# Expert layers: two units' routing weights spread by two 64-row matmuls on half arrays

## The chip, the cores and the metric

The kernel runs on one core of a Trainium2 chip. The metric is the device time of one launch in microseconds (us). The engines are named as the profile names them: PE is TensorE's matmuls, PEld its weight loads, DVE is VectorE, ACT is ScalarE, POOL is GpSimd, SP is SyncE.

## The reference, cut to what matters

The program is a chain of eleven layers over 2 x 1024 tokens of 128 channels. Four of them are mixture-of-experts layers: the GEGLU layer twice and the SwiGLU layer twice.

```python
# GEGLU layer, 15 experts, top 3, and one shared expert twice as wide
comb = jnp.zeros((T, E), xt.dtype).at[jnp.arange(T)[:, None], topk_idx].add(topk_w)
h = jnp.einsum('td,efd->etf', xt, fc1_w) + fc1_b[:, None, :]
xh, g = (h[..., :F], h[..., F:])
a = jax.nn.gelu(g, approximate=False) * xh * geglu_mult[:, None, :]
yexp = jnp.einsum('etf,edf->etd', a, fc2_w) + fc2_b[:, None, :]
y = jnp.einsum('etd,te->td', yexp, comb)
...
return (y + ys).reshape(s, b, d)        # ys: the shared expert

# SwiGLU layer, 32 experts of width 64, top 6, and one shared expert of width 128
hmid = jax.nn.silu(gate) * up
y = jnp.einsum('tei,ehi->teh', hmid, down_proj)
out = jnp.einsum('teh,te->th', y, combine) + shared_out

# each is used as
x = x + 0.5 * _L1_ffn_ref(_layernorm(x, axis=-1), ...)
```

So the hidden values of an expert are multiplied, token by token, by that expert's routing weight; the shared expert has the weight 1, and with the factor of the residual 0.5.

## The kernel before

All four layers are calls of `experts_ffn` (L858). Every token goes through every expert. The experts are cut into units of 128 hidden channels: GEGLU has U = 17 units (15 experts and a shared one of two units), SwiGLU also 17 (two experts side by side in each of 16 units, and the shared one). The 2048 tokens are NG = 4 groups of 512 columns. So a layer is ALL = 68 steps i, with group g = i // 17 and unit u = i % 17, and the four layers together are 272 steps.

Numbers are carried in two parts, a rounded one (fp32r, "high") and the rest ("low"). A step of PE is ten matmuls of 512 columns, each with 128 x 128 weights:

- `project_gate` and `project_up` (L983, L998; the matmuls are at L978, L979, L980), three each;
- `spread_comb` (L1004, matmul at L1013), one: it spreads the routing weights. `comb` holds the routing weights with the tokens as columns: its rows 0 to 63 are the rounded weights of up to 64 columns of the weight table, its rows 64 to 127 the rests of the same. `pick[:, u, :]` holds ones in the rows of unit u, so that the product has the routing weight of the unit, high and low summed, in each of 128 partitions. It goes to one of two PSUM banks, `comb_ps[i % 2]`, and may start when `hide(i - 2)` has read that bank;
- `project_down` (L1016; L1031, L1032, L1034), three, with a lag of three steps. The first one of a GEGLU group adds two bias matmuls at L1027.

The order of PE is written out by hand: in round i come `spread_comb(i - 1)`, `project_gate(i)`, `project_up(i)`, `project_down(i - 3)`, and at three rounds of a layer `turn_comb(g)` (L962, transposes at L970), which turns the routing table of the next group.

DVE does for each step `multiply(i)` (L1217 or L1220: up times the activated gate) and `hide(i)` (L1230 or L1233: that product times the spread weights from PSUM). ACT does the activation of the gate (L1096) and rounds the hidden values (L1103), POOL takes their rest (L925).

At the start of a layer the first two steps' gate and up projections run while DVE ranks the experts. Then a chain goes from engine to engine: DVE `weigh(0)` (L1196) writes two copies of the routing weights into the token-major table `tok`, PE turns it (L970), ACT rounds it into `comb` (L1088), DVE `leave_comb_low(0)` (L1203) overwrites rows 64 to 127 with the rests, and PE runs `spread_comb(0)` (L1013). In the first call of each kind DVE also writes `pick` between the two (L1296). The shared units have their own columns in the table, set to 0.5 by a memset (L1284).

Of the kernel before, what the change touches and what calls it, by code (L numbers as in the profile page):

```python
# [24 lines left out]
P = 128  # L25
# [751 lines left out]
PART = P // 2  # L777


class Experts:  # L780
# [6 lines left out]
    def __init__(self, tag, experts, top, halves, shared_units, func, biased):  # L787
        self.tag, self.experts, self.top, self.halves = tag, experts, top, halves
        self.units = experts // halves + shared_units
        self.columns = self.units * halves  # L790
# [67 lines left out]
def experts_ffn(k, ew, load_next=None):  # L858
# [29 lines left out]
    with ExitStack() as ctx:  # L888
# [10 lines left out]
        tok = s("comb_tok", [P, NT, 2, PART])  # L899
        unused = s("unused", [P, 2])  # L900
        either = s("either", [P, PART])
# [37 lines left out]
        def _(pe):  # L939
# [64 lines left out]
            def spread_comb(i):  # L1004
                g, u = divmod(i, U)
                if u == 0:
                    pe.wait_ge(comb_low.sem, comb_low.at(g + 1))
                if i == 0 and new:
                    pe.wait_ge(w_set.sem, w_set.at(1))
                if i >= 2:  # L1010

                    pe.wait_ge(weighted.sem, weighted.at(i - 1))
                nc.tensor.matmul(comb_ps[i % 2], pick[:, u, :], comb[:, group_of(g)], start=True,  # L1013
                                 stop=True).then_inc(comb_done.sem, 1)
# [137 lines left out]
        def _(dve):  # L1152
# [40 lines left out]
            def weigh(g):  # L1193
                ts = slice(g * GT, (g + 1) * GT)
                for part in range(2):
# [27 lines left out]
            def hide(i):  # L1223
                nc.vector.drain()

                dve.wait_ge(comb_done.sem, comb_done.at(i + 1))
                if i >= HB:
                    dve.wait_ge(hidden.sem, hidden.at(i - HB + 1))
                if m.biased:
                    ins = nc.vector.scalar_tensor_tensor(hid[:, i % HB, :], prod[:, i % 2, :], small[:, i % U, 2:3],  # L1230
                                                         comb_ps[i % 2], op0=ALU.mult, op1=ALU.mult)
                else:
                    ins = nc.vector.tensor_tensor(hid[:, i % HB, :], prod[:, i % 2, :], comb_ps[i % 2], ALU.mult)  # L1233
# [13 lines left out]
            if new:  # L1247
                nc.vector.tensor_tensor(either[:], k.ident[:, 0:PART], k.ident[:, PART:P], ALU.add)
# [35 lines left out]
            nc.vector.memset(tok[:, :, :, E:C], 0.5)  # L1284
# [5 lines left out]
            if new:  # L1290
# [5 lines left out]
                nc.vector.tensor_copy(pick[:].rearrange("p u (h f) -> p (u h) f", h=m.halves),  # L1296
# [38 lines left out]
    for sig in (gate_done, up_done, comb_done, gated, product, weighted, rounded, hidden, down):  # L1335
# [1834 lines left out]
def lay_out(inputs):  # L3170
# [21 lines left out]
    d["geglu_down_bias"] = np.concatenate([down_bias, down_bias])  # L3192
# [68 lines left out]
```

## Time and profile before

| | |
|---|---|
| median of 3 runs | 2503.75 us (2501.33 to 2503.94) |
| the profiled execution | 2503.85 us |
| its span, first to last instruction | 2502.1 us |
| PE busy | 2042.6 us (82%), 11750 matmuls |
| PEld busy | 1625.5 us (65%) |
| DVE busy | 1768.6 us (71%) |
| ACT busy | 1272.0 us (51%) |
| POOL busy | 1177.2 us (47%) |
| mean granted TensorE clock | 0.912 of full speed |
| the four expert layers | about 917 to 1100, 1165 to 1344, 1355 to 1531 and 1694 to 1870 us |

The expert layers are some 710 us of the span. The layers follow each other and each needs all of the one before, so what one of them gains or loses passes to the end. In a timeline row the first number is the start in us, the second the time from the start of the first to the end of the last instruction of the row, and x4 says that the row holds four. Matmuls are pipelined: one starts before the one ahead of it has ended, so the distance of two starts is what a matmul costs in a stream.

### The profile page before, as it was taken

Reading aid. Unit: us, or ns where it says so; the run is one execution under the profiler, and the core shown is the slowest. Engines: PE = TensorE matmul, PEld = TensorE weight load, DVE = VectorE, ACT = ScalarE, POOL = GpSimd, SP = SyncE. Lnnn points to the kernel's source line nnn. Section 1 sums busy time; section 2 is a strip of 40 time slices with the busy share of each in tenths; the row PEclk is TensorE's granted clock in tenths of the full one; section 3 lists DMA queues with packets and bytes.
Section 4 is the critical chain, followed back from the end, with each engine's and each line's share of the span. In section 5 each row is a group of like instructions: output and inputs, shape, how many; then the busy total and the mean of one; then the engine's idle time right before and its main releaser. Section 6 shows DMA issues by size and latency. Waiting matters only on the chain. (4 is left out here: it accounts for less than half of the span.)

```text
span 2502.1 us, 39069 instructions
## 1 busy us (share of the span) xinstructions
PE 2042.6 (82%) x11750; PEld 1625.5 (65%) x11775; DVE 1768.6 (71%) x4657; ACT 1272.0 (51%) x2389; POOL 1177.2 (47%) x1051
## 2 busy tenths in 40 slices
PE   4888859994888869976997998988983579999745
PEld 3666656663666658854886885667872468888634
DVE  4999953447999967657766765667667668787575
ACT  3666646653666645543555553335542257776321
POOL 3777751002776746531554653003541388887013
PEclk9999989996999979987997998998996789999978
DMA  3000000000000000001000000000000000000000
GB/s 110 1 0 0 0 15 1 0 0 0 1 0 0 0 1 1 1 5 54 1 1 1 1 1 27 1 6 4 1 1 0 1 10 4 5 6 0 19 0 17
DMA packets 16203, 18.64 MB, mean 7 GB/s; under 512 B 2208, under 2 KB 14048, under 8 KB 16096
## 3 DMA queue, kind: packets, MB, share of 16 engines
q1 hardware_dynamic: 16096, 17.35, 2.3%
q8 instruction: 50, 0.82, 0.1%
q14 instruction: 57, 0.47, 0.1%
HBM read 16.30 MB, written 1.05 MB: 7 GB/s over the span
## 5 line engine op out<-in xcount | busy, mean ns | idle before, releaser
L925 POOL TENSOR_TENSOR unit_hid_low<-unit_hid,unit_hid_high 128x512 fp32r<-128x512 f32 x272 | 351.6, 1293 | 329.9 <-ACT unit_hid_high L1103 329.3
L722 DVE SCALAR_TENSOR_TENSOR pk_chosen<-bank,pk_least,pk_sums 128x1024 f32<-128x1024 f32 x256 | 325.3, 1277 | 43.1 <-ACT pk_sums L620 26.0
L620 ACT COPY pk_sums<-bank 128x1024 f32<-128x1024 f32 x256 | 258.6, 1016 | 179.9 <-PE bank L506 174.8
L506 PE MATMUL bank<-pk_pick,pk_sim_both 128*128 128x512 f32 x512 | 197.3, 469 | 103.7 <-DVE pk_chosen L722 103.0
L425 POOL TENSOR_TENSOR pk_chosen<-pk_chosen 128x1024 f32<-128x1024 f32 x96 | 226.7, 2377 | 7.6 <-DVE pk_chosen L722 7.6
L978 PE MATMUL bank<-unit_x_high,units_high 128*128 128x512 f32 x544 | 219.2, 403 | 0.0
L979 PE MATMUL bank<-unit_x_low,units_high 128*128 128x512 f32 x544 | 218.5, 402 | 0.0
L980 PE MATMUL bank<-unit_x_high,units_low 128*128 128x512 f32 x544 | 217.8, 400 | 0.0
L1103 ACT CAST unit_hid_high<-unit_hid 128x512 fp32r<-128x512 f32 x272 | 167.2, 615 | 43.9 <-DVE unit_hid L1230 24.3
L506 PEld LDWEIGHTS bank<-pk_pick,pk_sim_both 128*128 128x128 f32 x512 | 82.5, 201 | 157.4 <-DVE pk_chosen L722 147.4
L513 PE MATMUL bank<-ident,pk_chosen 128*128 128x128 f32 x1280 | 175.0, 283 | 1.3 <-DVE pk_chosen L722 1.3
L513 PEld LDWEIGHTS bank<-ident,pk_chosen 128*128 128x128 f32 x1280 | 157.9, 146 | 23.9 <-issue 2.2
L1096 ACT ACTIVATE unit_gact<-bank,units_small 128x512 f32<-128x512 f32 x136 | 93.5, 689 | 124.3 <-PE bank L980 123.3
L1096 ACT ACTIVATE unit_gact<-bank 128x512 f32<-128x512 f32 x136 | 81.2, 599 | 128.4 <-PE bank L980 128.3
L1217 DVE SCALAR_TENSOR_TENSOR unit_prod<-bank,units_small,unit_gact 128x512 f32<-128x512 f32 x136 | 102.0, 750 | 62.4 <-ACT unit_gact L1096 60.2
L1220 DVE TENSOR_TENSOR unit_prod<-bank,unit_gact 128x512 f32<-128x512 f32 x136 | 93.9, 690 | 65.0 <-PE bank L980 62.1
L2670 POOL TENSOR_TENSOR dh_la<-dh_la_tok,causal 128x1024 fp32r<-128x1024 f32 x64 | 120.1, 1897 | 4.6
L1230 DVE SCALAR_TENSOR_TENSOR unit_hid<-unit_prod,units_small,bank 128x512 f32<-128x512 f32 x136 | 101.8, 748 | 29.0 <-PE bank L1013 24.3
L980 PEld LDWEIGHTS bank<-unit_x_high,units_low 128*128 128x128 f32 x544 | 105.3, 194 | 24.2
L979 PEld LDWEIGHTS bank<-unit_x_low,units_high 128*128 128x128 f32 x544 | 105.3, 194 | 24.0
L978 PEld LDWEIGHTS bank<-unit_x_high,units_high 128*128 128x128 f32 x544 | 105.6, 194 | 23.5
L1013 PE MATMUL bank<-unit_comb,units_pick 128*128 128x512 f32 x272 | 109.5, 405 | 7.1 <-DVE unit_comb L1203 7.1
(387 smaller groups left out, 5158.9 us busy)
## 6 DMA issues: line engine op xcount, KB each, us to landing
raw<-in_geglu_units SPq DMA_DIRECT2D x3, 774.0 KB, 7.5
raw<-in_swiglu_units SPq DMA_DIRECT2D x3, 768.0 KB, 7.6
dh_w_next<-in_de_w SPq DMA_DIRECT2D x8, 192.0 KB, 2.3
out_x<-x_res SPq DMA_DIRECT2D x1, 1024.0 KB, 5.1
raw<-in_geglu_units SPq DMA_DIRECT2D x1, 967.5 KB, 11.1
raw<-in_swiglu_units SPq DMA_DIRECT2D x1, 960.0 KB, 11.2
pk_down<-in_pk_downT SPq DMA_DIRECT2D x1, 512.0 KB, 5.2
pk_up<-in_pk_up SPq DMA_DIRECT2D x1, 512.0 KB, 6.5
```

What stands on the lines that cost most here:

```text
L425: nc.gpsimd.tensor_tensor(chosen[:, 2 * c, :], chosen[:, 2 * c, :], chosen[:, 2 * c + 1, :], ALU.add).then_inc(paired.sem, 1)
L506: ins = nc.tensor.matmul(sums_ps[:, 2 * b + e, :], both[:, odd, h, :], pk.pick[:, e * PK_K // 2:(e + 1) * PK_K // 2, :].rearrange("p i j - ...
L513: ins = nc.tensor.matmul(comb_ps[j // 4][:, (j % 4) * P:(j % 4 + 1) * P], chosen[:, h, j * P:(j + 1) * P], k.ident[:], start=(first and j ...
L620: nc.scalar.copy(sums_sb[:, b, :].rearrange("p (e n) -> p e n", e=2), sums_ps[:, 2 * b:2 * b + 2, :]).then_inc(sums_out.sem, 1)
L722: nc.vector.scalar_tensor_tensor(chosen[:, h, :].rearrange("p (e n) -> p e n", e=2), sums_ps[:, 2 * b:2 * b + 2, :], least2[:, odd, h:h + ...
L925: nc.gpsimd.tensor_tensor(hid_low[:, i % HB, :], hid[:, i % HB, :], hid_high[:, i % HB, :].bitcast(FP32), ALU.subtract).then_inc(hidden.se ...
L978: nc.tensor.matmul(to, w_hi, x_high[:, tokens], start=True, stop=False)
L979: nc.tensor.matmul(to, w_hi, x_low[:, tokens], start=False, stop=False)
L980: return nc.tensor.matmul(to, w_lo, x_high[:, tokens], start=False, stop=True)
L1096: nc.scalar.activation(gact[:, i % 2, :], gate_ps[i % 2], m.func, bias=b).then_inc(gated.sem, 1)
L1103: nc.scalar.copy(hid_high[:, i % HB, :], hid[:, i % HB, :]).then_inc(rounded.sem, 1)
L2670: ins = nc.gpsimd.tensor_tensor(la[:, q % 2, i, :, :, :].rearrange("p t h n -> p (t h) n"), la_tok[:, i, :, :].rearrange("p t h -> p (t h) ...
```

## The change

- The table has 32 rows per part in place of 64, and four parts in place of two: rows 0 to 31 rounded weights, 32 to 63 their rests, 64 to 95 rounded weights again, 96 to 127 rests again. So each half of `comb`, of 64 rows, holds the whole table.
- `spread_comb` runs for even units alone. It issues two matmuls of 64 rows: the first from rows 0 to 63 for unit u into `comb_ps[0]`, the second from rows 64 to 127 for unit u + 1 into `comb_ps[1]`. Both need both banks free, so it waits for `hide(i - 1)`.
- The last unit of each group, a shared one, takes no spread; its `hide` is a multiplication by 0.5 (and by its factor in GEGLU) with no PSUM operand.
- `weigh` writes four copies, `leave_comb_low` works on two strips of 32 rows, and `pick` has one unit less to fill. SwiGLU's memset of 0.5 goes; GEGLU's stays.

```diff
-PART = P // 2
+PART = P // 4
...
-        self.columns = self.units * halves
+        self.columns = (self.units - 1) * halves
...
-        tok = s("comb_tok", [P, NT, 2, PART])
+        tok = s("comb_tok", [P, NT, 4, PART])
...
             def spread_comb(i):
                 g, u = divmod(i, U)
+                if u % 2 or u == U - 1:
+                    return
...
-                if i >= 2:
-
-                    pe.wait_ge(weighted.sem, weighted.at(i - 1))
-                nc.tensor.matmul(comb_ps[i % 2], pick[:, u, :], comb[:, group_of(g)], start=True,
-                                 stop=True).then_inc(comb_done.sem, 1)
+                if i >= 1:
+
+                    pe.wait_ge(weighted.sem, weighted.at(i))
+                for half in range(2):
+                    own = slice(half * 2 * PART, (half + 1) * 2 * PART)
+                    nc.tensor.matmul(comb_ps[half], pick[own, u + half, :], comb[own, group_of(g)], start=True,
+                                     stop=True).then_inc(comb_done.sem, 1)
...
-                for part in range(2):
+                for part in range(4):
                     ins = nc.vector.tensor_tensor(tok[:, ts, part, 0:E], lg[:, ts, :], over(r[:, ts], GT), ALU.mult)
...
-                rest = comb[PART:P, group_of(g)]
-                nc.vector.tensor_tensor(rest, comb_t_ps[PART:P, :], rest.bitcast(FP32),
-                                        ALU.subtract).then_inc(comb_low.sem, 1)
+                for half in range(2):
+                    own = slice((2 * half + 1) * PART, (2 * half + 2) * PART)
+                    rest = comb[own, group_of(g)]
+                    ins = nc.vector.tensor_tensor(rest, comb_t_ps[own, :], rest.bitcast(FP32), ALU.subtract)
+                ins.then_inc(comb_low.sem, 1)
...
             def hide(i):
+                g, u = divmod(i, U)
                 nc.vector.drain()
-
-                dve.wait_ge(comb_done.sem, comb_done.at(i + 1))
+                if u < U - 1:
+
+                    dve.wait_ge(comb_done.sem, comb_done.at((U - 1) * g + u + 1))
                 if i >= HB:
                     dve.wait_ge(hidden.sem, hidden.at(i - HB + 1))
-                if m.biased:
...
+                if u == U - 1:
+                    ins = nc.vector.tensor_scalar(hid[:, i % HB, :], prod[:, i % 2, :], small[:, u, 2:3] if m.biased else 1.0,
+                                                  0.5, ALU.mult, ALU.mult)
+                elif m.biased:
...
-                nc.vector.tensor_tensor(either[:], k.ident[:, 0:PART], k.ident[:, PART:P], ALU.add)
+                nc.vector.tensor_tensor(both[:], k.ident[:, 0:2 * PART], k.ident[:, 2 * PART:P], ALU.add)
+                nc.vector.drain()
+                nc.vector.tensor_tensor(either[:], both[:, 0:PART], both[:, PART:2 * PART], ALU.add)
...
-            nc.vector.memset(tok[:, :, :, E:C], 0.5)
+            if C > E:
+                nc.vector.memset(tok[:, :, :, E:C], 0.5)
...
-                nc.vector.tensor_copy(pick[:].rearrange("p u (h f) -> p (u h) f", h=m.halves),
+                nc.vector.tensor_copy(pick[:, 0:U - 1, :].rearrange("p u (h f) -> p (u h) f", h=m.halves),
```

## Rows read from the trace of the kernel before

**Rows 1.** A layer's steady stretch: busy time, PEclk is granted clock.

```profile
core 0: us, PE busy (x) PEld busy (x) DVE busy (x) ACT busy (x) POOL busy (x), PEclk, DMA share, GB/s
1181.10:1342.00 160.90, 160.76 (x699) 129.02 (x699) 111.97 (x190) 84.76 (x140) 87.44 (x68) 1.00 0.00 1
```

**Rows 2.** PE's timeline in the stream of the first layer.

```profile
1066.83 0.40 PE L1034 MATMUL bank<-unit_hid_low,units_high 128*128 128x512 f32 x1
1067.06 0.40 PE L1013 MATMUL bank<-unit_comb,units_pick 128*128 128x512 f32 x1
1067.29 0.40 PE L978 MATMUL bank<-unit_x_high,units_high 128*128 128x512 f32 x1
...
1069.40 0.40 PE L1013 MATMUL bank<-unit_comb,units_pick 128*128 128x512 f32 x1
```

**Rows 3.** PE's timeline in the last attention: full arrays, half-column pairs, full arrays.

```profile
2050.73 0.39 PE L2794 MATMUL bank<-dh_qs,dh_states 128*128 128x128 f32 x2
2051.05 0.33 PE L2801 MATMUL bank<-dh_pr,dh_v 128*64 128x128 f32 x2
...
2051.76 0.39 PE L2801 MATMUL bank<-dh_pr,dh_v 128*64 128x128 f32 x4
2051.87 0.28 PE L2801 MATMUL bank<-dh_pr,dh_v 128*64 128x128 f32 x2
2052.08 0.33 PE L2754 MATMUL bank<-ident,dh_k 128*128 128x128 f32 x1
```

**Rows 4.** PE's timeline in the first attention: full arrays of 512 columns, then quarter-column fours.

```profile
396.73 1.02 PE L1473 MATMUL bank<-fv_qx,fv_kf 128*128 128x512 f32 x2
397.16 0.59 PE L1473 MATMUL bank<-fv_qx,fv_kf 128*128 128x512 f32 x1
397.68 0.32 PE L1482 MATMUL bank<-fv_qx,fv_state 128*32 128x128 f32 x4
```

**Rows 5.** The same attention, PE and weight loads: quarter columns, then full arrays.

```profile
394.22 0.29 PE L1491 MATMUL bank<-fv_prod,fv_val 128*32 128x128 f32 x4
394.44 0.38 PE L1438 MATMUL bank<-fv_xt,fv_qkw 128*128 128x128 f32 x1
394.65 0.50 PE L1438 MATMUL bank<-fv_xt,fv_qkw 128*128 128x128 f32 x3
394.44 0.30 PEld L1438 LDWEIGHTS bank<-fv_xt,fv_qkw 128*128 128x128 f32 x2 [0.20 <-issue]
```

**Rows 6.** PE's timeline in the feed-forward layer: eight matmuls of 128 rows, four of 96.

```profile
1931.15 1.60 PE L2386 MATMUL bank<-f_down,f_ht 128*128 128x128 f32 x12 [1.14 <-ACT f_ht L2418]
```

**Rows 7.** DVE at the start of the first and the third expert layer.

```profile
929.73 1.37 DVE L1196 TENSOR_TENSOR unit_comb_tok<-unit_logits,unit_recip 128x60 f32<-128x60 f32 x2
931.52 2.41 DVE L1296 CAST units_pick<-unit_either 128x2176 fp32r<-128x2176 f32 x1
1369.50 0.49 DVE L1196 TENSOR_TENSOR unit_comb_tok<-unit_logits,unit_recip 128x128 f32<-128x128 f32 x2
1369.91 1.29 DVE L1296 CAST units_pick<-unit_either 128x2176 fp32r<-128x2176 f32 x1
```

**Rows 8.** The start of the second expert layer, DVE and PE.

```profile
1178.68 0.35 DVE L1196 TENSOR_TENSOR unit_comb_tok<-unit_logits,unit_recip 128x60 f32<-128x60 f32 x2
1180.41 0.69 DVE L1203 TENSOR_TENSOR unit_comb<-bank,unit_comb 64x512 fp32r<-64x512 f32 x1 [1.37 <-ACT unit_comb L1088]
1181.16 0.73 PE L1013 MATMUL bank<-unit_comb,units_pick 128*128 128x512 f32 x2 [1.40 <-DVE unit_comb L1203]
```

**Rows 9.** Steps 21 to 23 of the first layer, on DVE and PE.

```profile
989.43 0.75 DVE L1230 SCALAR_TENSOR_TENSOR unit_hid<-unit_prod,units_small,bank 128x512 f32<-128x512 f32 x1 [0.16 <-issue]
990.61 0.40 PE L1013 MATMUL bank<-unit_comb,units_pick 128*128 128x512 f32 x1
```

**Rows 10.** The last step of the first layer, on PE, DVE and PE.

```profile
1095.06 0.40 PE L1013 MATMUL bank<-unit_comb,units_pick 128*128 128x512 f32 x1
1095.57 0.75 DVE L1230 SCALAR_TENSOR_TENSOR unit_hid<-unit_prod,units_small,bank 128x512 f32<-128x512 f32 x1 [0.16 <-PE bank L1013]
1098.37 0.50 PE L1034 MATMUL bank<-unit_hid_low,units_high 128*128 128x512 f32 x1 [0.62 <-POOL unit_hid_low L925]
```

More of the change, by code:

```diff
@@ L898, in experts_ffn @@
         st, r = s("stat", [P, NT]), s("recip", [P, NT])
-        tok = s("comb_tok", [P, NT, 2, PART])
+        tok = s("comb_tok", [P, NT, 4, PART])
         unused = s("unused", [P, 2])
-        either = s("either", [P, PART])
+        either, both = s("either", [P, PART]), s("both", [P, 2 * PART])
         block = ctx.enter_context(nc.Block())
@@ L1223, in hide @@
             def hide(i):
+                g, u = divmod(i, U)
                 nc.vector.drain()
-                dve.wait_ge(comb_done.sem, comb_done.at(i + 1))
+                if u < U - 1:
+                    dve.wait_ge(comb_done.sem, comb_done.at((U - 1) * g + u + 1))
                 if i >= HB:
                     dve.wait_ge(hidden.sem, hidden.at(i - HB + 1))
-                if m.biased:
-                    ins = nc.vector.scalar_tensor_tensor(hid[:, i % HB, :], prod[:, i % 2, :], small[:, i % U, 2:3],
-                                                         comb_ps[i % 2], op0=ALU.mult, op1=ALU.mult)
+                if u == U - 1:
+                    ins = nc.vector.tensor_scalar(hid[:, i % HB, :], prod[:, i % 2, :], small[:, u, 2:3] if m.biased else 1.0,
+                                                  0.5, ALU.mult, ALU.mult)
+                elif m.biased:
+                    ins = nc.vector.scalar_tensor_tensor(hid[:, i % HB, :], prod[:, i % 2, :], small[:, u, 2:3],
+                                                         comb_ps[u % 2], op0=ALU.mult, op1=ALU.mult)
                 else:
-                    ins = nc.vector.tensor_tensor(hid[:, i % HB, :], prod[:, i % 2, :], comb_ps[i % 2], ALU.mult)
+                    ins = nc.vector.tensor_tensor(hid[:, i % HB, :], prod[:, i % 2, :], comb_ps[u % 2], ALU.mult)
                 ins.then_inc(weighted.sem, 1)
@@ L1334, in experts_ffn @@
     w_set.passed(1 * new)
-    for sig in (gate_done, up_done, comb_done, gated, product, weighted, rounded, hidden, down):
+    comb_done.passed(ALL - NG)
+    for sig in (gate_done, up_done, gated, product, weighted, rounded, hidden, down):
         sig.passed(ALL)
@@ L3191, in lay_out @@
     down_bias[:15], down_bias[15] = f["L1_ffn_fc2_b"], f["L1_ffn_s_fc2_b"]
-    d["geglu_down_bias"] = np.concatenate([down_bias, down_bias])
+    d["geglu_down_bias"] = np.concatenate([down_bias, down_bias, np.zeros((2 * PART, P), np.float32)])
     gu = f["L2_ffn_gate_up_proj"].reshape(16, 2, 2, 64, P)
```

## Prediction

> **What bounds the kernel now.** I read the page's busy shares first, then the stretches of the expert layers, since only they are changed. In the steady part of a layer PE is busy for 160.76 of 160.90 us at the full granted clock (2.4 GHz), DVE for 112, ACT for 85, POOL for 87 [rows 1]. So PE alone sets the time there. The timeline gives the price of one of its matmuls: L1034, L1013 and L978 start 0.23 us apart, and from one spread to the next are 2.34 us, ten matmuls [rows 2]. A record lasts 0.40 us, but the next one starts under it; only the distance of the starts counts. Spreads are 272 of these, 272 x 0.23 = 63 us. At the start of a layer PE is not the bound: L1013 stood 1.40 us waiting for DVE's `leave_comb_low` [rows 8]. At its end it waits for POOL [rows 10].
>
> **What two half-array matmuls cost in a stream of full ones.** This is the whole question. Step by step:
>
> (a) Do the two run at once? No matmul of 64 rows is in the trace. The nearest are matmuls on half and quarter arrays cut by columns. Four of 32 columns lie within 0.32 us, and the record of one lasts 0.30, so the four start within 0.02 us [rows 4]. Pairs of 64 columns follow each other every 0.11 us (2051.76 to 2051.87), which is what one full matmul of that length takes (L2794: two in 0.39, one in 0.28) [rows 3]. So array parts do work side by side. I take a pair at the price of one, 0.23 us; the bounds are 0.23 and 0.46.
>
> (b) What does going from the full array to parts of it cost? L2794 starts at 0.11 us distance; its last start is 2050.85, so the next would come at 2050.96. The first pair starts at 2051.05: 0.09 late. Back again: the last pair starts at 2051.87, the full L2754 at 2052.08, 0.21 later in place of 0.11: 0.10 [rows 3]. For 512 columns the same: L1473 has 0.43 from start to start and L1482 comes 0.52 after the last, 0.09 late [rows 4]. It doesn't grow with the length, so I read it as the array running empty.
>
> (c) The weights. In the stream they are loaded under the matmul ahead and cost nothing. Behind a change they aren't: the load of L1438 starts with its matmul at 394.44, and the first matmul's record is 0.38 where the later ones have 0.50 - 2 x 0.11 = 0.28 [rows 5]. So 0.10 us for weights of 128 columns. For 64 columns it is half of that (0.33 against 0.28, rows 3), so it goes by columns. The half-array matmuls here have 128 columns of weights: 0.10 again, for both at once.
>
> (d) A change of mode thus costs 0.09 + 0.10 = 0.19, and each pair needs two, one in and one out, since a pair stands alone among full matmuls. A pair costs 0.23 + 0.38 = 0.61 us; it replaces two full spreads, 0.46. **Plus 0.15 us per pair.** There are 8 pairs in a group, 4 groups, 4 layers: 128. Of these 124 stand in a full stream: 18.6 us. The first of each layer comes when PE is empty anyway; it pays one change and saves one matmul, about 0.
>
> What could make (b) and (c) not hold: rows aren't columns. One row speaks for that. Twelve matmuls, four of them with 96 rows, took 1.60 us, that is (1.60 - 0.38) / 11 = 0.11 each, no price for the change of height [rows 6]. But a matmul of 96 rows starting at row 0 can run as a full array with idle rows; two halves with sums of their own can't. I take the price of the columns, and zero as the other end.
>
> The Trainium skill, page "TensorEngine Tiling (Array Packing)", section "Tiling Modes", says that changing the tiling mode, as against the tile, drains the TensorE. By this rule alone, with rows as with columns, the switch is paid here. Its figures aren't needed, as the trace has its own. The trace agrees for columns, by the 0.09 of rows 3.
>
> **The last unit** takes no spread: one matmul of 0.23 less in each of 16 groups. In 12 of them it is in the stream: -2.8 us. In the fourth group of a layer the spread of step 67 isn't what PE lacks; the chain there runs from the up projection over `multiply`, `hide`, ACT and POOL to L1034, which waits. `hide` started at 1095.57 behind the spread and took 0.75 [rows 10]. After the change it starts some 0.1 earlier and reads no PSUM. A copy of one SBUF tensor, L1296, made 2176 columns in 1.29 us, some 0.3 for 512 [rows 7]; with a fixed part I take 0.45, so 0.4 saved per layer, -1.6 us (bounds -0.4 and -2).
>
> **The start of a layer** is a chain, and DVE is in it twice. Two more copies in `weigh(0)`: two took 0.35 us in the second layer, 0.49 in the third (taken for the fourth too), and 1.37 in the first, where POOL was at work beside it [rows 7, 8]. A second pair costs about 0.28, 0.42, 0.42 and 1.0. `leave_comb_low` becomes two operations; the old one, of the same 512 columns, takes 0.69 [rows 8], and fewer rows make a DVE operation no shorter, so 0.65 more per layer, 2.6. `pick` has 2048 columns for 2176, at 2.41 us 0.14 less in the first layer [rows 7]; in the third it is hidden by ACT. SwiGLU's small memset goes, -0.1 in two layers. Sum: 2.1 + 2.6 - 0.3 = +4.4 us, bounds 3 and 6. The second `either` addition lies in DVE's wait for the standard deviation: nothing.
>
> **What is hidden.** The other 12 `leave_comb_low` cost DVE 0.69 more each, the other `weigh` 0.3 to 1: DVE has 49 us free in a stretch of 161 [rows 1]. The new wait is `weighted.at(i)`, one step tighter. Queued behind it on PE are the pair and then all projections. Where DVE is latest, behind the add of a finished group, `hide(22)` ends at 989.43 + 0.75 = 990.18 and the next pair would start at 990.61 [rows 9]: met, by 0.4 us. In the first layer's crowded rounds it may fail a few times: 0 to 4 us, I take 0.
>
> **Sum** against the profiled execution's 2503.85 us (its span of 2502.1 and 1.75 around it, which the change doesn't touch; 0.1 above the median): + 18.6 - 2.8 - 1.6 + 4.4 = + 18.6, so 2522.4. I give 2522 us. With the bounds of the small terms and 0.12 to 0.20 per pair the likeliest case has 2513 to 2535.
>
> **The rivals.**
>
> 1. *Row halves cost no change of mode.* Then a pair saves 0.23: 128 x 0.23 = 29.5, and with the other terms (-2.8 - 1.6 + 4.4 = 0) 2474. For: rows 6, and that a row half leaves the columns, and so the way the moving data enters, as they are. Against: rows 3 to 5, thrice the same price. The deciding point is the distance from L1034 to the pair: 0.23 or 0.32. Chance 0.17. The Trainium skill, "TensorE: Matmul & The Clock Gate", Part 3, gives the span of packed tiles as one matmul plus some 4 ns for each further tile, with no term for a change; that is this rival.
>
> 2. *The array runs empty, but the weights are already there.* Half arrays have their own weights, and a load might go ahead under the matmul in front. A pair costs 0.23 + 0.18 = 0.41, 0.05 less than now: 2503.85 - 6 = 2498. If it holds on one side only, about 2510 (0.10 x 124 = 12 more). Chance 0.10.
>
> 3. *The halves run one after the other and the changes are paid.* Another 128 x 0.23 = 29.4 us: 2552. Against: (a). Chance 0.07.
>
> 4. *One after the other, no change of mode:* the change does nothing on PE but drop the last unit, 2504. Chance 0.04.
>
> 5. *The tighter wait of the pair takes over.* If `hide(i - 1)` is late by over the 0.4 us of rows 9 in the rounds with a DVE load (three adds and three `leave_comb_low` a layer, 24 in all, some 0.5 us each), 12 us come on top of the sum: 2534. Chance 0.04.
>
> **How the numbers follow.** The forecast has 0.58. Slower by over 0.2% (about what a measurement can tell from no change, 5 us) are the forecast, rivals 3 and 5 and a small part of 2: 0.70. Faster are rival 1 and half of 2: 0.23. Within are rival 4 and the rest of 2: 0.07. The range takes in rival 1, 2, 4 and the forecast with its bounds, and leaves out rival 3 and the far ends: 2472 to 2536. Its width is the doubt about one thing, whether row halves pay the change.
>
> **What would show it.** In the profile after: L1034 to the first half 0.32 us and more between starts, the two halves within 0.02, the next L978 about 0.42 behind, its weight load starting with it and not under the pair; a step pair of 4.8 us where two steps take 4.67 now. L1013 with 256 records of 64 rows. At each layer's start L1013 some 1 us later. The prediction is wrong if the starts around the pair stay at 0.23 (rival 1), if the halves start 0.23 apart (3, 4), or if PE is seen waiting for `hide` ahead of the pairs (5).

## The result and the profile after

The changed kernel takes 2530.84 us, median of 4 runs (2529.13 to 2532.28), against 2503.32 for the kernel before, measured beside it (2501.33 to 2503.94). The ratio is 1.0117 [1.0098, 1.0137]: slower, by 27.5 us. The forecast said slower, by 18.6 us, 2522; the time lies in the range of the likeliest case (2513 to 2535), 9 us above the forecast. The profiled execution has a span of 2528.0 us.

The page of the changed kernel, busy time:

```profile
PE 2067.9 (82%) x11734; PEld 1593.6 (63%) x11759; DVE 1793.3 (71%) x4705; ACT 1271.3 (50%) x2389; POOL 1177.9 (47%) x1051
```

PE was given 16 matmuls less, and half of the remaining spreads cost it nothing if pairs run side by side. Still a layer takes longer. I measured each expert layer from the start of its first L948 transpose to the start of its last output transpose (L1040 before, L1044 after), in us:

| kernel | layer 1 | layer 2 | layer 3 | layer 4 | sum |
|---|---|---|---|---|---|
| before | 185.7 | 180.4 | 180.8 | 179.0 | 725.9 |
| after | 191.3 | 187.3 | 189.0 | 186.4 | 754.1 |
| difference | +5.6 | +6.9 | +8.2 | +7.5 | +28.2 |

The rest of the span makes 1776.2 us before and 1773.9 after. So the whole difference lies in the layers that the change touches. One stretch of such a layer by its windows, which answers to [rows 1]; the columns are those of there:

```profile
core 0: us, PE busy (x) PEld busy (x) DVE busy (x) ACT busy (x) POOL busy (x), PEclk, DMA share, GB/s
1186.70:1350.00 163.30, 163.24 (x686) 119.40 (x687) 115.04 (x198) 83.86 (x139) 85.24 (x66) 0.99 0.00 1
```

PE is busy for 163.24 of 163.30 us at 0.99 of the full clock. It waits for nobody; it has fewer matmuls in a longer time. The extra time must be between the starts of its own instructions. PE's timeline in the stream of the first layer, which answers to [rows 2]:

```profile
1069.74 0.40 PE L1036 MATMUL bank<-unit_hid_high,units_low 128*128 128x512 f32 x1
1069.98 0.40 PE L1038 MATMUL bank<-unit_hid_low,units_high 128*128 128x512 f32 x1
1070.31 0.51 PE L1017 MATMUL bank<-unit_comb,units_pick 64*128 64x512 f32 x2
1070.74 0.50 PE L978 MATMUL bank<-unit_x_high,units_high 128*128 128x512 f32 x1
1071.08 0.40 PE L979 MATMUL bank<-unit_x_low,units_high 128*128 128x512 f32 x1
```

The weight loads of the same stretch:

```profile
1069.75 0.19 PEld L1038 LDWEIGHTS bank<-unit_hid_low,units_high 128*128 128x128 f32 x1
1070.31 0.19 PEld L1017 LDWEIGHTS bank<-unit_comb,units_pick 64*128 64x128 f32 x2 [0.37 <-issue]
1070.74 0.19 PEld L978 LDWEIGHTS bank<-unit_x_high,units_high 128*128 128x128 f32 x1 [0.25 <-issue]
1070.85 0.19 PEld L979 LDWEIGHTS bank<-unit_x_low,units_high 128*128 128x128 f32 x1
```

Read the starts. L1038 to the pair: 0.33 us instead of 0.23 (in the trace 0.327 in the GEGLU layers and 0.318 in the SwiGLU layers). Both halves are in one row of 0.51 us; singly they start 3 to 4 ns apart, so they do run at once. The pair to L978: 0.43. L978 to L979: 0.34. Part of the reason is in the second listing: L1038's load starts at the same time as the matmul ahead of it, that is 0.23 before its own matmul, but the load of L1017 starts with its own matmul, and so does that of L978. From L1038 to L979 there are 1.10 us where a stream with two full spreads has 4 x 0.233 = 0.93: some 0.17 more per pair.

By groups of tokens, from output transposes to output transposes: 40.56 us before and 41.58 after in a GEGLU layer (+1.02), 39.03 and 40.43 in a SwiGLU layer (+1.40). PE's timeline, the output transposes of two groups of each kind of layer:

```profile
1024.92 0.49 PE L1044 MATMUL bank<-ident,unit_out_t 128*128 128x128 f32 x3
1066.52 0.49 PE L1044 MATMUL bank<-ident,unit_out_t 128*128 128x128 f32 x3
...
1473.90 0.49 PE L1044 MATMUL bank<-ident,unit_out_t 128*128 128x128 f32 x3
1514.33 0.49 PE L1044 MATMUL bank<-ident,unit_out_t 128*128 128x128 f32 x3
```

With one spread less (-0.23) and eight pairs, a pair costs (1.02 + 0.23) / 8 = 0.16 us more than two full spreads in GEGLU, and (1.40 + 0.23) / 8 = 0.20 in SwiGLU.

### The profile page after: what moved, and what is told of

Read it like the earlier page. It is cut to its first block and busy times, and to the rows that moved or that the text cites. A ratio compares the mean times of both kernels' runs of the same rounds, so it can differ in the third digit from the quotient of the medians.

```text
span 2528.0 us, 39075 instructions
## 1 busy us (share of the span) xinstructions
PE 2067.9 (82%) x11734; PEld 1593.6 (63%) x11759; DVE 1793.3 (71%) x4705; ACT 1271.3 (50%) x2389; POOL 1177.9 (47%) x1051
## 5 line engine op out<-in xcount | busy, mean ns | idle before, releaser
L925 POOL TENSOR_TENSOR unit_hid_low<-unit_hid,unit_hid_high 128x512 fp32r<-128x512 f32 x272 | 351.6, 1293 | 357.8 <-ACT unit_hid_high L1107 357.5
L506 PE MATMUL bank<-pk_pick,pk_sim_both 128*128 128x512 f32 x512 | 196.0, 466 | 104.4 <-DVE pk_chosen L722 103.6
L978 PE MATMUL bank<-unit_x_high,units_high 128*128 128x512 f32 x544 | 233.6, 429 | 0.1
L979 PE MATMUL bank<-unit_x_low,units_high 128*128 128x512 f32 x544 | 219.1, 403 | 0.0
L978 PEld LDWEIGHTS bank<-unit_x_high,units_high 128*128 128x128 f32 x544 | 105.2, 193 | 51.5 <-issue 31.9
L979 PEld LDWEIGHTS bank<-unit_x_low,units_high 128*128 128x128 f32 x544 | 105.5, 194 | 18.5
L1241 DVE SCALAR_TENSOR_TENSOR unit_hid<-unit_prod,units_small,bank 128x512 f32<-128x512 f32 x128 | 95.6, 747 | 28.2 <-PE bank L1017 16.2
L1244 DVE TENSOR_TENSOR unit_hid<-unit_prod,bank 128x512 f32<-128x512 f32 x128 | 88.0, 687 | 32.8 <-PE bank L1017 20.7
```

Source lines behind the costliest of these rows:

```text
L506: ins = nc.tensor.matmul(sums_ps[:, 2 * b + e, :], both[:, odd, h, :], pk.pick[:, e * PK_K // 2:(e + 1) * PK_K // 2, :].rearrange("p i j - ...
L925: nc.gpsimd.tensor_tensor(hid_low[:, i % HB, :], hid[:, i % HB, :], hid_high[:, i % HB, :].bitcast(FP32), ALU.subtract).then_inc(hidden.se ...
L978: nc.tensor.matmul(to, w_hi, x_high[:, tokens], start=True, stop=False)
L979: nc.tensor.matmul(to, w_hi, x_low[:, tokens], start=False, stop=False)
```

## The experiments

My theory was that of the forecast: each pair pays two changes of mode (array empty, weights exposed), the rest is small. The rivals that were still open: the pairing itself, through its tighter wait; the second set of DVE operations; and that it is the 64-row matmul, not the change, that is dear. So the change was first split into steps, each kernel holding one thing more than the last. "Layers" is the sum of the table above; "time" is the median minus that of the kernel before, measured beside it. The ratio and its 95% interval are those on record; they can differ from the ratio of the two medians by up to 0.0006. Traces are of one execution each, and two of them can differ in a layer with the same code in it (by up to 1.3 us, experiment 9).

**1. The last unit alone**, in the kernel before.

```diff
 def spread_comb(i):
     g, u = divmod(i, U)
+    if u == U - 1:
+        return
...
 def hide(i):
+    if u == U - 1:
+        ins = nc.vector.tensor_scalar(hid[:, i % HB, :], prod[:, i % 2, :], small[:, u, 2:3] if m.biased else 1.0,
+                                      0.5, ALU.mult, ALU.mult)
```

> The kernel before, and only the last unit of each group takes no spread (its hide multiplies by 0.5 without a PSUM operand); full arrays, the old table of two parts, the old waits. My theory: 12 matmuls of 0.23 in the stream (-2.8 us) and a shorter tail chain in four layers (-0.4 each, -1.6), so 2503.3 - 4.4 = about 2499. Rival (the last unit was hidden anyway): 2503.

Measured: 2499.62 against 2501.91, ratio 0.9991 [0.9981, 1.0002], time -2.3 us. Layers -2.2, -0.3, -0.5, -0.9: -3.9. Twelve spreads that lie in the stream are 12 x 0.23 = 2.8 of it. Another 1.2 us is the `pick` copy of the first layer, which this edit makes one unit smaller:

```profile
928.86 1.22 DVE L1303 CAST units_pick<-unit_either 128x2048 fp32r<-128x2048 f32 x1
```

It took 2.41 us with 2176 columns [rows 7], so 1.19 less and not the 0.14 of the forecast, and `leave_comb_low(0)` and the first spread come 1.19 us sooner. It does not go by the number of columns: the 2176 columns of the third layer take 1.29. They are 34 columns of the table spread 64 wide there, in the first layer 17 spread 128 wide, and now 16. Every kernel here with the 17 takes 2.41, every one with the 16 takes 1.22; why is not shown.

The tail did not give what was forecast. DVE and POOL at the last unit of the second layer:

```profile
1333.08 1.21 DVE L1233 TENSOR_SCALAR unit_hid<-unit_prod,units_small 128x512 f32<-128x512 f32 x1
1332.71 1.29 POOL L925 TENSOR_TENSOR unit_hid_low<-unit_hid,unit_hid_high 128x512 fp32r<-128x512 f32 x1 [1.04 <-ACT unit_hid_high L1105]
```

The new `hide` takes 1.21 us, not the 0.45 of the forecast, nor the 0.75 of the old one, which lay wholly under a POOL operation and was not held up (kernel before, the same unit):

```profile
1339.77 0.75 DVE L1230 SCALAR_TENSOR_TENSOR unit_hid<-unit_prod,units_small,bank 128x512 f32<-128x512 f32 x1 [0.16 <-PE bank L1013]
1339.34 1.29 POOL L925 TENSOR_TENSOR unit_hid_low<-unit_hid,unit_hid_high 128x512 fp32r<-128x512 f32 x1 [1.04 <-ACT unit_hid_high L1103]
```

In experiment 1 POOL is at work from 1332.71 to 1334.00, and `hide` ends at 1334.29, 0.29 behind it: it reads as if its own work of some 0.3 us began when POOL was through. The changed kernel has the same: all 16 of these operations take 1.21 us or longer.

```profile
L1238 DVE TENSOR_SCALAR unit_hid<-unit_prod,units_small x8: 1206/1216/1533, 974.8 to 1350.8; 128x512 f32<-128x512 f32 x8
L1238 DVE TENSOR_SCALAR unit_hid<-unit_prod x8: 1262/1266/1568, 1425.0 to 1894.3; 128x512 f32<-128x512 f32 x8
```

(The view of one line; least, median and longest in ns.) The Trainium skill, "SBUF — State Buffer", on who interferes with whom, says that VectorE and GpSimd share one pair of ports, which a GpSimd instruction holds to its end, and that a `tensor_scalar` can want it. The 0.29 us fits; what no run here shows is which port it was.

**2. The table, too:** four copies of the weights, two subtractions, the new `pick`, the last unit; spreads single on the full array at their old places, with the old wait. All four copies hold the same, so the full matmul sums them twice, and `either` is halved.

```diff
-    if i >= 1:
-        pe.wait_ge(weighted.sem, weighted.at(i))
-    for half in range(2):
-        own = slice(half * 2 * PART, (half + 1) * 2 * PART)
-        nc.tensor.matmul(comb_ps[half], pick[own, u + half, :], comb[own, group_of(g)], ...)
+    if i >= 2:
+        pe.wait_ge(weighted.sem, weighted.at(i - 1))
+    nc.tensor.matmul(comb_ps[u % 2], pick[:, u, :], comb[:, group_of(g)], ...)
...
+    nc.vector.tensor_scalar(either[:], either[:], 0.5, 1.0, ALU.mult, ALU.mult)
```

> The changed kernel's table of four parts, its four weigh copies and two-strip leave_comb_low, its last unit; but each unit is spread alone, by one full 128-row matmul, at the place and with the waits of the kernel before (pick holds 0.5, since the table now stands twice in the rows). No mode change, no tighter wait. My theory: the mode changes cost 62 pairs x 0.16 in GEGLU and 62 x 0.20 in SwiGLU (the per-group gain of the trace), 22 us, and the tighter wait 2 x 1.9 us, so 2530.8 - 22 - 4 = about 2505. Rival (the table's DVE work is what costs): 2520 or more.

Measured: 2508.56 against 2501.91, 1.0025 [1.0013, 1.0038], +6.7 us. Layers +5.2. Against experiment 1 the DVE work of the table costs 8.9 us by time and 9.0 by layers; the forecast had 4.7 for it (4.4 with what `pick` and `memset` give back).

**3. The pairs, too, but of full matmuls:** both spreads at once, with the tighter wait, on 128 rows.

```diff
 for half in range(2):
-    own = slice(half * 2 * PART, (half + 1) * 2 * PART)
-    nc.tensor.matmul(comb_ps[half], pick[own, u + half, :], comb[own, group_of(g)], ...)
+    nc.tensor.matmul(comb_ps[half], pick[:, u + half, :], comb[:, group_of(g)], ...)
```

> The changed kernel with two full 128-row matmuls in place of the two half-array ones, everything else as changed, the places, pairs and the tighter wait too (pick holds 0.5). Only the half arrays are undone. My theory: two in a row cost 0.47 in place of 0.63 to 0.66 for the half pair, so 22 us less than the changed kernel: about 2509, and PE still waits for hide ahead of step 8's pair in the first and third expert layer. Rival (the pairing and its wait cost, not the half arrays): 2525 or more.

Measured: 2508.58 against 2501.91, 1.0027 [1.0016, 1.0037], +6.7 us, as experiment 2. Layers +7.2, which is 2 more. Now what parts this kernel from the changed one is 64 rows instead of 128 (and the one scaling of `either`, outside the stream), and that is 27.5 - 6.7 = 20.8 us by time, 28.2 - 7.2 = 21.0 by layers. Its stream on PE:

```profile
1003.27 0.40 PE L1037 MATMUL bank<-unit_hid_low,units_high 128*128 128x512 f32 x1
1003.50 0.63 PE L1016 MATMUL bank<-unit_comb,units_pick 128*128 128x512 f32 x2
1003.97 0.40 PE L978 MATMUL bank<-unit_x_high,units_high 128*128 128x512 f32 x1
```

0.23 to the pair and 0.47 on to L978, where the half arrays have 0.33 and 0.43. Twice the rows, and sooner through. Nor does PE pay behind it: L978 to L979 is 0.23 in GEGLU, 0.34 behind a half pair.

**4. Each pair twice**, inside one stay on half arrays. The second pair writes the same results again.

```diff
+    for turn in range(2):
         for half in range(2):
...
+            if turn == 1:
+                ins.then_inc(comb_done.sem, 1)
```

> The changed kernel with each pair of half-array matmuls issued twice in a row into the same banks (the second overwrites the first with the same values). It doubles the half-array matmuls and leaves the number of changes of mode. My theory: the price sits in going to half arrays and back, and a second pair inside costs one matmul's distance, 0.23: + 128 x 0.23 = 29.5, about 2560. Rival (each half-array matmul is slow in itself): a second pair costs 0.63 like the first, + 80 us, 2611.

Measured: 2561.93 against 2501.91, 1.0251 [1.0228, 1.0274], +60.0 us. Layers +57.0, that is 28.8 above the changed kernel, / 128 = 0.225 us for one more pair.

```profile
1005.66 0.40 PE L1041 MATMUL bank<-unit_hid_low,units_high 128*128 128x512 f32 x1
1005.99 0.73 PE L1018 MATMUL bank<-unit_comb,units_pick 64*128 64x512 f32 x4
1006.64 0.50 PE L978 MATMUL bank<-unit_x_high,units_high 128*128 128x512 f32 x1
1005.98 0.30 PEld L1018 LDWEIGHTS bank<-unit_comb,units_pick 64*128 64x128 f32 x4 [0.37 <-issue]
```

From the first half to L978 there are 0.65 us for four matmuls, where two had 0.43. A pair in company costs 0.23, one full matmul. The other 0.38 of a pair's 0.61 belong to the way in and out. Taken singly, the starts are 0.332 us from the first pair to the second and 0.323 from there to L978. The first pair's weights are loaded with its own matmuls, the second pair's under the first. So the 0.10 of the weights shows behind the first pair, the other 0.09 at the way out, and the two prices are seen apart.

**5. Both halves on the same rows** (0 to 63). Both row halves hold the same copy of the weights, so the same values are computed.

```diff
-    own = slice(half * 2 * PART, (half + 1) * 2 * PART)
+    own = slice(0, 2 * PART)
```

> The changed kernel, but both 64-row matmuls of a pair read rows 0 to 63 (which hold the whole table), so both want the same half of the array. My theory (halves run side by side only if they are different halves): the two no longer start 3 ns apart but one after the other, + 128 x 0.23 = 29 us or more, 2560. Rival (the side by side start is only how the records look, or the second was never hidden): no change, 2531.

Measured: 2566.81 against 2501.17, 1.0261 [1.0235, 1.0286], +65.6 us. Layers +64.7, 36.5 above the changed kernel, 0.29 per pair.

```profile
1007.04 0.40 PE L1038 MATMUL bank<-unit_hid_low,units_high 128*128 128x512 f32 x1
1007.36 0.73 PE L1017 MATMUL bank<-unit_comb,units_pick 64*128 64x512 f32 x2
1008.02 0.50 PE L978 MATMUL bank<-unit_x_high,units_high 128*128 128x512 f32 x1
```

The way in is the same 0.32, but the two make 0.66 to L978 instead of 0.43: the second half starts 0.335 us behind the first and no longer runs beside it. That is what the pair gains by being on different rows, 0.23 us. Over 128 pairs that is 29.8 of the 36.5 us. The other 6.7 aren't in the stream. Most of it is the clock: over the 7 us behind the first pair of layers 2, 3 and 4 the mean granted clock is 0.50, 0.50 and 0.50, where the changed kernel has 0.77, 0.75 and 0.61. By an estimate from these, 7 x (0.27 + 0.25 + 0.11) = 4.4 us.

**6. Each half alone**, at the place of its unit: 256 stays on half arrays in place of 128.

```diff
-    if u % 2 or u == U - 1:
+    if u == U - 1:
         return
...
+    own = slice(u % 2 * 2 * PART, (u % 2 + 1) * 2 * PART)
+    nc.tensor.matmul(comb_ps[u % 2], pick[own, u, :], comb[own, group_of(g)], ...)
```

> The changed kernel's table and half arrays, but each unit's half-array matmul stands alone at the place and with the waits that the spread had in the kernel before: 256 trips to half arrays with one matmul each in place of 128 with two. My theory: the price is per trip, 0.63 to 0.66 us, so 128 more trips add 128 x 0.64 = 82 us to the changed kernel (less the 4 us of its tight wait): about 2609. Rival (the price is per half-array matmul, or per pair of instructions on different halves): no change, 2527 to 2531.

Measured: 2607.25 against 2503.14, 1.0421 [1.0390, 1.0451], +104.1 us. Layers +104.4.

```profile
1006.01 0.40 PE L1037 MATMUL bank<-unit_hid_low,units_high 128*128 128x512 f32 x1
1006.33 0.49 PE L1016 MATMUL bank<-unit_comb,units_pick 64*128 64x512 f32 x1
1006.75 0.50 PE L978 MATMUL bank<-unit_x_high,units_high 128*128 128x512 f32 x1
1007.09 0.40 PE L979 MATMUL bank<-unit_x_low,units_high 128*128 128x512 f32 x1
```

0.32, 0.42, 0.34: the same three distances as for a pair, with one matmul inside. The price hangs on the stay, not on how many matmuls are in it. Against experiment 2, the same kernel on the full array, 256 stays cost 104.4 - 5.2 = 99.2 us by layers, 0.39 each: the 0.38 of the forecast.

**7. `weigh` in one operation** of the changed kernel, to see the wait of the pair. In the stream of the changed kernel the pair waits for DVE at three places, one in the first layer and two in the third. DVE and PE in the first layer, then PE in the third:

```profile
946.27 3.87 DVE L1200 TENSOR_TENSOR unit_comb_tok<-unit_logits,unit_recip 128x60 f32<-128x60 f32 x4
951.63 0.61 DVE L1200 TENSOR_TENSOR unit_comb_tok<-unit_logits,unit_recip 128x60 f32<-128x60 f32 x4
953.06 0.75 DVE L1241 SCALAR_TENSOR_TENSOR unit_hid<-unit_prod,units_small,bank 128x512 f32<-128x512 f32 x1 [0.16 <-issue]
953.86 0.50 PE L1017 MATMUL bank<-unit_comb,units_pick 64*128 64x512 f32 x2 [1.33 <-DVE unit_hid L1241]
...
1398.05 0.50 PE L1017 MATMUL bank<-unit_comb,units_pick 64*128 64x512 f32 x2 [0.52 <-DVE unit_hid L1244]
1404.47 0.50 PE L1017 MATMUL bank<-unit_comb,units_pick 64*128 64x512 f32 x2 [1.57 <-DVE unit_hid L1244]
```

The same four little copies take 0.61 us when POOL leaves them alone, and 3.87 when it is at work (it was from 946.84 to 950.06 without a break); `hide` is then late, and PE stands for 1.33 us with the pair and all projections queued behind. That is rival 5, at a few places.

```diff
-    for part in range(4):
-        ins = nc.vector.tensor_tensor(tok[:, ts, part, 0:E], lg[:, ts, :], over(r[:, ts], GT), ALU.mult)
+    nc.vector.tensor_tensor(tok[:, ts, :, 0:E], lg[:, ts, :].unsqueeze(2).to_broadcast([P, GT, 4, E]),
+                            r[:, ts].unsqueeze(2).unsqueeze(3).to_broadcast([P, GT, 4, E]), ALU.mult)
```

> The changed kernel, but weigh writes its four copies with one DVE instruction of 4 x 4 x E elements in place of four instructions. My theory: the start chain is shorter by 0.2 us a layer, and in the first and third expert layer the weigh copies, which took 3.87 us beside POOL, keep hide back less, so the wait of 1.3 to 1.6 us ahead of step 8's pair goes or shrinks: 2 to 4 us less than the changed kernel, about 2528. Rival (what DVE lacks beside POOL is by element, not by instruction): no change, 2531.

Measured: 2527.65 against 2501.17, 1.0100 [1.0081, 1.0120], +26.5 us, 1.0 less than the changed kernel, which two intervals of some 0.2% don't part. Layers +26.6 against +28.2, the gain in the first (+3.7 for +5.6). DVE and PE:

```profile
946.12 1.07 DVE L1199 TENSOR_TENSOR unit_comb_tok<-unit_logits,unit_recip 128x240 f32<-128x240 f32 x1
1397.56 1.30 DVE L1199 TENSOR_TENSOR unit_comb_tok<-unit_logits,unit_recip 128x512 f32<-128x512 f32 x1
1400.38 0.50 PE L1017 MATMUL bank<-unit_comb,units_pick 64*128 64x512 f32 x2 [0.48 <-DVE unit_hid L1244]
```

That reads as if one operation waits for POOL once and four wait four times: 1.07 us for 3.87, and the wait of 1.33 is gone. In the third layer some of it stays.

**8. A delay at the start alone.** The table's DVE work cost 9 us where I had added up 4.7. In the second layer PE now waits 2.10 us ahead of its first pair instead of 1.40 [rows 8], and then runs slowly. The changed kernel's first pair, and its windows just behind:

```profile
1186.76 0.79 PE L1017 MATMUL bank<-unit_comb,units_pick 64*128 64x512 f32 x2 [2.10 <-DVE unit_comb L1209]
...
1186.70:1189.70 3.00, 2.94 (x7) 2.11 (x8) 2.77 (x5) 1.15 (x2) 0.63 (x1) 0.50 0.00 0
```

The same 3 us of the kernel before, behind its L1013 at 1181.16:

```profile
1181.10:1184.10 3.00, 2.94 (x13) 2.40 (x14) 2.77 (x5) 1.21 (x2) 0.63 (x1) 1.00 0.00 0
```

7 matmuls at a granted clock of 0.50 (1.2 GHz), where there were 13 at 1.00 (2.4 GHz). To see whether the delay alone does it, the kernel before got one more DVE operation ahead of `leave_comb_low(0)`, into a buffer that nothing reads yet; this work is not in the reference.

```diff
+    if g == 0:
+        nc.vector.tensor_tensor(hid[PART:P, HB - 1, :], comb_t_ps[PART:P, :], rest.bitcast(FP32), ALU.subtract)
     nc.vector.tensor_tensor(rest, comb_t_ps[PART:P, :], rest.bitcast(FP32), ...)
```

> The kernel before, with one more DVE subtraction of 64 x 512 (into an unused hidden buffer) ahead of leave_comb_low of the first group: 0.69 us more in the start chain of each expert layer, nothing else; the added work is not part of the reference. Theory A (the delay costs what it lasts): + 4 x 0.6 to 0.7 = 2.6 us, PE's granted clock behind it as before. Theory B (the longer idle time of PE also brings the clock down where it was up, in the second layer): 1.5 us on top in the second layer, + 4 to 5 us, and a granted clock of about 0.50 in the 3 us behind the first spread where the kernel before shows 1.00.

Measured: 2507.18 against 2503.14, 1.0024 [1.0008, 1.0040], +4.0 us. Layers 0.0, +2.4, +0.7, +2.0: +5.1, for four delays of 0.62, 2.5 us. PE's wait and the window behind it in the second layer:

```profile
1174.78 1.09 PE L1013 MATMUL bank<-unit_comb,units_pick 128*128 128x512 f32 x2 [2.01 <-DVE unit_comb L1205]
```

```profile
1174.73:1177.73 3.00, 2.95 (x7) 2.37 (x8) 2.78 (x4) 1.16 (x2) 0.64 (x1) 0.54 0.00 0
```

0.6 us more of standing still, and the clock falls here as well. But the clock doesn't hang on the wait alone. In the second layer all eight kernels that wait 2.0 to 2.1 us have a granted clock of 0.50 to 0.56 in the 3 us behind their first spread. Of the four that wait 1.40, three have 1.00, and one, experiment 10, has 0.58:

```profile
1175.10:1178.10 3.00, 3.00 (x8) 2.41 (x9) 2.80 (x5) 1.21 (x2) 0.69 (x1) 0.58 0.00 0
```

So the longer wait was followed by the fall each time; the shorter one can be, too.

In layers 2 and 4 the delay costs some three to four times itself; in the first nothing; in the third about itself. The clock accounts for that. Mean granted clock of the 7 us behind the first spread, in which PE is busy throughout:

| kernel | layer 1 | layer 2 | layer 3 | layer 4 |
|---|---|---|---|---|
| before | 0.64 | 1.00 | 0.71 | 0.76 |
| experiment 8, the delay | 0.74 | 0.76 | 0.70 | 0.56 |
| experiment 1 | 0.80 | 1.00 | 0.61 | 0.79 |
| experiment 2, the table | 0.67 | 0.76 | 0.66 | 0.62 |

By an estimate from these, the delay of 0.62 and 7 us times the change of the clock make -0.1, 2.3, 0.7 and 2.0 us; measured are 0.0, 2.4, 0.7 and 2.0. In layers 1, 3 and 4 the clock is at 0.50 behind the first spread with or without the delay, and how long it stays there differs between kernels with the same code in that layer too (layer 4 of experiment 9 has 0.71, of experiment 1 0.79). So what layers 1 and 4 add and take off may be chance; the second layer's part is the one that the delay can be held for. The time alone would leave room for theory A: its interval is +2.0 to +10.0 us.

**9. No shared unit takes a spread** (kernel before; two units in GEGLU, one in SwiGLU), as the weight of all of them is the constant 0.5. That is what the experiments point to: fewer spreads, no half arrays.

```diff
-    self.columns = self.units * halves
+    self.columns = (self.units - 1) * halves
...
 def spread_comb(i):
+    if u >= U - S:
+        return
...
 def hide(i):
+    if u >= U - S:
+        ins = nc.vector.tensor_scalar(hid[:, i % HB, :], prod[:, i % 2, :], small[:, u, 2:3] if m.biased else 1.0,
+                                      0.5, ALU.mult, ALU.mult)
```

> The kernel before, and no shared unit takes a spread: two units of 17 in GEGLU, one in SwiGLU. Full arrays, old table. hide of these units is a multiplication by a constant with both operands in SBUF. My theory: 12 matmuls of 0.23 in the stream as in the kernel with the last unit alone, and 8 more in GEGLU, -1.8; but the tail keeps hide's 1.21 us beside POOL, which gave 0.4 to 0.6 back per layer. 2502 - 2.5 - 1.8 = about 2498. Rival (PE was not short of these): 2500 to 2502.

Measured: 2493.74 against 2501.17, 0.9968 [0.9957, 0.9979], -7.4 us: faster than both kernels. By layers, though, only -2.2, -0.8, +0.2, +0.4, in sum -2.4; the rest of the span, which is the same instruction for instruction, makes 1770.7 instead of 1776.2. Over the twelve profiled executions this rest lies between 1770.7 and 1778.0, so the one execution had luck there. The interval of the times says 5 to 11 us faster and the layers say 2.4; the two don't meet, and which is nearer the edit's own share is open. The layers have their own spread: the SwiGLU layers here are the same code as in experiment 1, and take 0.8 and 1.3 us longer.

**10. And no `hide` for them:** `multiply` writes the hidden tensor itself; GEGLU's factor goes into the shared units' down weights, on ACT.

```diff
+    if u >= U - S:
+        ins = nc.vector.scalar_tensor_tensor(hid[:, i % HB, :], up_ps[i % 2], small[:, u, 0:1] if m.biased else 0.5,
+                                             gact[:, i % 2, :], op0=ALU.add if m.biased else ALU.mult, op1=ALU.mult)
...
 def hide(i):
+    if u >= U - S:
+        nc.vector.drain().then_inc(weighted.sem, 1)
+        return
```

> As the kernel whose shared units take no spread, and their hide is gone too: multiply writes the hidden values at once, in SwiGLU with the factor 0.5, in GEGLU with the factor moved into the shared units' down weights once, by ACT, in the first expert layer. My theory: hide of the last unit took 1.21 us because it waited for POOL's operation beside it; without it the tail of each layer is shorter by 1.21 + 0.1 and by the wait, some 1.3 us in four layers, 5 us, so about 2493. Rival (the tail is set by POOL's own three operations): 2497 to 2498.

Measured: 2492.99 against 2501.17, 0.9963 [0.9951, 0.9975], -8.2 us. Layers -3.5, -0.7, -1.7, -1.4: -7.4, 5 us shorter than experiment 9; by time the two can't be told apart. DVE and POOL at the tail of the second layer:

```profile
1332.69 0.75 DVE L1230 SCALAR_TENSOR_TENSOR unit_hid<-bank,units_small,unit_gact 128x512 f32<-128x512 f32 x1 [1.35 <-ACT unit_gact L1099]
1333.19 2.54 POOL L926 TENSOR_TENSOR unit_hid_low<-unit_hid,unit_hid_high 128x512 fp32r<-128x512 f32 x2 [0.81 <-ACT unit_hid_high L1106]
```

With an operand in PSUM the operation has 0.75 us again, and POOL's last two run back to back. From POOL's last but one to the last matmul of the layer there are 2.6 us, where experiment 9 has 3.6. The second layer shows only -0.7 because its clock fell, as seen in experiment 8.

## Why the forecast was right in sign and too low

Experiments 1 to 3 and the changed kernel split the 27.5 us; each line is the step to the next kernel, in us. The 0.3 that the forecast took off for `pick` and `memset` stands in the first line, as experiment 1 has them:

| term | forecast | by time | by layers |
|---|---|---|---|
| last unit, in the stream and in the tail, `pick`, `memset` | -4.7 | -2.3 | -3.9 |
| DVE work of the table at the start | +4.7 | +8.9 | +9.0 |
| pairs and their tighter wait | 0 (0 to 4) | 0.0 | +2.1 |
| 128 changes to half arrays and back | +18.6 | +20.8 | +21.0 |
| sum | +18.6 | +27.5 | +28.2 |

(The columns add up to within 0.1 us, from rounding. A median is known to some 3 us, so by time the small lines are not told from their forecasts; the layers are of one execution each.)

- **(a) The halves run at once: right.** 3 to 4 ns apart, and experiment 4 gives 0.225 for a pair among pairs; on the same rows (experiment 5) they take 0.23 more. Rivals 3 and 4 fall.
- **(b) The array runs empty, 0.09: right in size,** in and out. L1038 to the pair has 0.327 (0.32 forecast), and experiment 4 shows the way out apart. The price read from columns holds for rows. Rival 1, which had named this distance as the deciding point, falls. That the late start is the array running empty is a reading; the runs show the 0.09. The Trainium skill, "TensorEngine Tiling (Array Packing)", section "Tiling Modes", says that a change of the mode drains the TensorE; the starts around each pair agree.
- **(c) The weights are exposed, 0.10: right.** The load starts with its own matmul on either side; 0.427 (0.42 to 0.43 forecast) and 0.338. Rival 2 falls.
- **(d) 0.15 per pair: right in GEGLU, low in SwiGLU.** 0.16 and 0.20. In SwiGLU the full stream is faster to begin with (0.227 us from start to start, GEGLU 0.233), and from L979 behind a pair the next five distances are 0.229 to 0.236. I had taken both kinds of layer from one GEGLU stretch. 64 x 0.05 = 3.2 us, where the gap of this term is 2.2 to 2.4. Why they take that long to settle is open.
- **The tail: wrong, with the wrong sign.** This is the step "with a fixed part I take 0.45, so 0.4 saved per layer". From POOL's last but one L925 to the last matmul of L1034 (L1038 after) a GEGLU layer had 3.24 us and a SwiGLU layer 3.15, and all four have 3.62 to 3.64 (1350.47 to 1354.11, below): +0.4 and +0.5, in sum +1.7 in place of -1.6. I had priced the operation by a copy of the same kind that ran alone, though [rows 10] has POOL's L925 at work in the same tail. DVE, POOL and PE of the changed kernel:

```profile
1350.47 1.29 POOL L925 TENSOR_TENSOR unit_hid_low<-unit_hid,unit_hid_high 128x512 fp32r<-128x512 f32 x1 [0.79 <-ACT unit_hid_high L1107]
1350.84 1.21 DVE L1238 TENSOR_SCALAR unit_hid<-unit_prod,units_small 128x512 f32<-128x512 f32 x1
1354.11 0.50 PE L1038 MATMUL bank<-unit_hid_low,units_high 128*128 128x512 f32 x1 [0.61 <-POOL unit_hid_low L925]
```

- **`pick`: mis-sized.** The forecast had 0.14 less in the first layer, by columns; it is 1.19 less (experiment 1). [rows 7] held the warning: the same 2176 columns at 2.41 us in one layer and 1.29 in the other. The error went the other way from that of the tail and hid a part of it: experiment 1 has -2.3 by time, and by layers -3.9, of which -2.8 + 1.7 - 1.2 = -2.3 is accounted for. The other 1.6 is no more than the layers differ by themselves.
- **The start: the delays right, the clock left out.** The delays were as added up: from experiment 1 to 2 the first spread comes 0.96, 0.97, 1.10 and 1.55 us later behind the start of its layer, 4.6 in sum for the 4.7 forecast, and the two subtractions take 1.39 for the one's 0.69. What was missing is the granted clock behind it, priced at nothing. By the table of experiment 8 it costs 7 x (0.13 + 0.24 - 0.05 + 0.17) = 3.4 us more, an estimate; 1.0 of the 9.0 stays open. That in the second layer the longer wait brought it down is seen in eight kernels of eight; of the four with the shorter wait one fell too. How much of the rest is chance, one trace per kernel can't say.
- **The tighter wait: near its forecast, 0 to 2 us.** The steady rounds meet it as [rows 9] said. What it costs is at one place of the first layer and two of the third: the 1.33 us of experiment 7, and there 0.52 and 1.57. Rival 5 in small.
- **What was hidden, was:** the other twelve `leave_comb_low` show nowhere on PE in the steady stretch of the second layer, where PE stood 0.06 of 163.30 us.
- **In sum** the sign comes from the 0.15 per pair, which was worked out from rows and held. The small terms were forecast to cancel to nothing and came to 6.7 (experiment 3): the clock, with some 3.4, and the tail, with 3.3, pulled one way, `pick`, with 1.1, the other. The range was wide for the sake of rival 1, so that the time lies in it says little of these terms.

## What to carry to other kernels

Half arrays side by side pay only if one stay on them holds enough work: here going there and back cost 0.38 us, and a pair gained 0.23 over two full matmuls, so a lone pair loses 0.15 (0.20 in SwiGLU), and by an estimate from these numbers two pairs in a row would win 0.03 to 0.08 (not tried with a kernel that needs both). Before replacing an operation by one that reads only SBUF, look at what POOL does at that moment; the duration of the same operation alone says little. An operation's time read at one shape is not to be scaled by its columns when the trace has the same columns at another price. And a delay ahead of a PE stream is to be priced with the granted clock behind it, not by its own length.

## What the runs showed of the hardware

- A change between full arrays and row halves costs 0.09 us of later start and 0.10 of exposed weights each way, as much as one to column parts [rows 3 to 5]; one matmul in a stay pays as much as two side by side (experiment 6). The twelve of [rows 6], four of them with 96 rows, pay nothing.
- A `tensor_scalar` from SBUF to SBUF of 512 columns ended 0.29 us behind POOL's instruction, 1.21 us in all, where one with an operand in PSUM took 0.75 under it; four little `tensor_tensor` took 3.87 us beside POOL and 0.61 without.
- A copy of one tensor to 17 x 128 columns took 2.41 us, to 34 x 64 columns 1.29, to 16 x 128 columns 1.22.
- At the start of the second layer, PE idle for 2.0 to 2.1 us was followed by a granted clock of 0.50 to 0.56 over the next 3 us in eight kernels of eight; idle for 1.40 us, by 1.00 in three kernels and 0.58 in one.
